# Pairwise dots of 32 features: the last two loads in parts of one unit, and six of the first group's row stores issued by GpSimd in pieces

**Profiler page.** One profiled execution on the slowest core, in us unless ns is written; L12 is line 12 of the kernel. 1 busy time (PEld: TensorE's weight loads), 2 busy tenths in 40 slices (PEclk: granted clock), 3 DMA queues, 4 the chain that ended last, 5 costly groups with the idle time before them and its releaser, 6 DMA issues.

```text
span 718.9 us, 36087 instructions
## 1 busy us (share of the span) xinstructions
PE 539.5 (75%) x16384; PEld 530.4 (74%) x16384; DVE 482.9 (67%) x1016; ACT 405.5 (56%) x1017; POOL 0.2 (0%) x4
## 2 busy tenths in 40 slices
PE   5677977787787786777877676977776778778775
PEld 5667977787777786777877676977776678778775
DVE  3456986586666685675775766766857657668665
ACT  3346865565555564564665655655646546557554
POOL 0000000000000000000000000000000000000000
PEclk9799999999999999998999999999999999989998
DMA  9999999999999999999999999999999999999996
GB/s 381 423 426 422 428 434 426 435 429 430 433 427 431 429 431 433 432 429 431 432 428 433 432 430 433 431 429 429 433 428 434 431 431 431 432 432 429 430 427 235
DMA packets 17394, 304.81 MB, mean 424 GB/s; under 512 B 3424, under 2 KB 3424, under 8 KB 4064
## 3 DMA queue, kind: packets, MB, share of 16 engines
q1 hardware_dynamic: 16800, 303.54, 98.9%
q10 hardware_dynamic: 576, 1.05, 0.4%
HBM read 268.44 MB, written 36.14 MB: 424 GB/s over the span
## 4 chain that ended last, share of the span: by engine, by line
DMA 70%; PE 26%; issue 2%; SPq 0%; ACT 0%; DVEq 0%; DVE 0%
DMA x<-later_x 70%; PE gram L101 26%; SPq L187 0%; DVEq L68 0%; DVE whole L128 0%; ACT packed L128 0%; ACT packed L130 0%
## 5 line engine op out<-in xcount | busy, mean ns | idle before, releaser
L101 PE MATMUL gram<-x 128*64 128x64 f32 x16384 | 539.5, 232 | 171.8 <-DMA x<-later_x 151.0
L101 PEld LDWEIGHTS gram<-x 128*64 128x64 f32 x16384 | 530.4, 148 | 180.7 <-issue 123.5
L128 DVE COPY packed<-gram 32x512 f32<-32x512 f32 x504 | 343.3, 681 | 228.4 <-PE gram L101 174.4
L128 ACT COPY packed<-gram 32x512 f32<-32x512 f32 x504 | 290.8, 577 | 303.8 <-PE gram L101 249.4
L130 DVE COPY packed<-gram 32x192 f32<-32x192 f32 x504 | 170.1, 338 | 0.0
L130 ACT COPY packed<-gram 32x192 f32<-32x192 f32 x504 | 154.7, 307 | 0.0
L128 DVE COPY whole<-gram 32x512 f32<-32x512 f32 x8 | 5.4, 681 | 1.4 <-PE gram L101 1.3
L128 ACT COPY whole<-gram 32x512 f32<-32x512 f32 x8 | 4.6, 578 | 2.4 <-PE gram L101 2.4
L128 ACT ACT_TABLE_LOAD x1 | 1.3, 1283 | 0.8 <-PEq L246 0.8
L246 POOL MEMSET const-uint8-127<- 128x1 uint8 x1 | 0.1, 102 | 0.0
L246 POOL MEMSET const-bfloat16-1.0<- 128x1 bf16 x1 | 0.1, 101 | 0.0
## 6 DMA issues: line engine op xcount, KB each, us to landing
x<-later_x SPq DMA_DIRECT2D x83, 3072.0 KB, 26.3
dots<-packed SPq DMA_DIRECT2D x52, 342.0 KB, 24.0
dots<-packed SPq DMA_DIRECT2D x52, 270.0 KB, 26.8
x<-first_x SPq DMA_DIRECT2D x4, 1024.0 KB, 7.9
x<-later_x SPq DMA_DIRECT2D x3, 1024.0 KB, 23.4
whole_dots<-whole ACTq DMA_DIRECT2D x4, 256.0 KB, 7.4
dots<-packed SPq DMA_DIRECT2D x4, 228.0 KB, 14.2
dots<-packed SPq DMA_DIRECT2D x4, 180.0 KB, 14.7
```

The source lines that it names most:

```text
L101: last = nc.tensor.matmul(own, x[:, b, cols], x[:, b, cols], start=True, stop=True)
L128: done = copy(to[:, 0:FOURS, :, :], dots)
```

**Old kernel.**

| what | value |
|---|---|
| time, median of 3 runs | 720.05 us (719.83 to 720.15) |
| time of the profiled execution | 720.72 us |
| its span | 718.9 us |
| PE busy | 539.5 us (75%) |
| DVE busy | 482.9 us (67%) |
| ACT busy | 405.5 us (56%) |
| POOL busy | 0.2 us |
| DMA queue q1 (loads and row stores) | 16800 packets, 303.54 MB, 98.9% of 16 engines' span |
| all transfers | 304.81 MB, mean 424 GB/s |
| chain that ended last | DMA x<-later_x 70%, PE gram L101 26%, issue 2% |

**Task.**

```python
def _L0_rec_ref(x):                      # x: (16384, 32, 128) float32
    dot = jnp.einsum('bnd,bmd->bnm', x, x)
    iu, ju = jnp.triu_indices(32, k=1)
    return dot[:, iu, ju]                # (16384, 496)
```

**Change tried.** The last two loads, not only the last, come in three parts of one unit, and the semaphores for the later parts exist for both ring places. Of the first group's eight row stores, SyncE keeps q = 6 and 7. Stores 0 to 5 go to GpSimd's DMA queue, which issues them all as soon as the first group is copied, as twice 14 pieces. A piece holds 4 or 8 of the 16 rows, and all columns, the first column alone, or all but the first. Counted in blocks of four rows, the sequence has a block of one column in places 1, 5, 9 and 13 of each 16. The data written are the same.

```diff
+PARTED_LOADS = 2
+EASED = [[0, 1, 2], [3, 4, 5]]
+PIECES = [(0, slice(0, 4), slice(0, None)), (0, slice(4, 8), slice(0, 1)), (0, slice(8, 16), slice(0, None)),
+          (0, slice(4, 8), slice(1, None)), (1, slice(0, 4), slice(0, 1)), (1, slice(0, 4), slice(1, None)),
+          (1, slice(4, 8), slice(0, None)), (1, slice(8, 12), slice(0, None)), (1, slice(12, 16), slice(0, 1)),
+          (1, slice(12, 16), slice(1, None)), (2, slice(0, 8), slice(0, None)), (2, slice(8, 12), slice(0, 1)),
+          (2, slice(12, 16), slice(0, None)), (2, slice(8, 12), slice(1, None))]
+EASED_STORES = len(EASED) * len(EASED[0])
...
-                    elif part == LOAD_RING - 1:
-                        pe.wait_ge(later_loaded[unit - 1], turn * 16 + 16)
+                    elif part in later_loaded:
+                        pe.wait_ge(later_loaded[part][unit - 1], turn * 16 + 16)
...
-            eng.wait_ge(stored[1], FOURS * 16)
+            eng.wait_ge(stored[1], (FOURS - EASED_STORES) * 16)
+            eng.wait_ge(eased_stored, len(EASED) * len(PIECES) * 16)
...
+        def windows(tiles, buffer, q, rows=slice(0, ROWS), cols=slice(0, None)):
+            begin = SHARED * q + 1
+            end = begin + (WINDOWS[q] if cols.stop is None else cols.stop)
+            return packed[q + rows.start * FOURS:q + (rows.stop - 1) * FOURS + 1:FOURS, buffer,
+                          (begin + cols.start) * tiles:end * tiles]
...
-                if n < LOADS - 1:
-                    load(n, slice(0, UNITS_PER_LOAD), x_loaded[n % LOAD_RING])
-                    if n % LOAD_RING == LOAD_RING - 1:
-                        for u in range(1, UNITS_PER_LOAD):
-                            sp.sem_inc(later_loaded[u - 1], 16)
+                part = n % LOAD_RING
+                if n < LOADS - PARTED_LOADS:
+                    load(n, slice(0, UNITS_PER_LOAD), x_loaded[part])
+                    for later in later_loaded.get(part, []):
+                        sp.sem_inc(later, 16)
                 else:
                     for u in range(UNITS_PER_LOAD):
-                        load(n, slice(u, u + 1), later_loaded[u - 1] if u else x_loaded[n % LOAD_RING])
+                        load(n, slice(u, u + 1), later_loaded[part][u - 1] if u else x_loaded[part])
...
                         if group == 0:
-                            store(0, FIRST_TILES, 1, q)
+                            if q not in sum(EASED, []):
+                                store(0, FIRST_TILES, 1, q)
...
+        @block.gpsimd
+        def _(pool):
+            wait_copied(pool, FIRST_UNITS)
+            for stores in EASED:
+                for n, rows, cols in PIECES:
+                    q = stores[n]
+                    to = rows_out(0, FIRST_TILES, q)[rows, cols.start * FIRST_TILES:(cols.stop or WINDOWS[q]) * FIRST_TILES]
+                    pool.dma_start(to, windows(FIRST_TILES, 1, q, rows, cols)).then_inc(eased_stored, 16)
```

More of the change, by code:

```diff
@@ L80, in pairwise_dots_kernel @@
         x_loaded = [sem(f"x_loaded{b}") for b in range(LOAD_RING)]
-        later_loaded = [sem(f"later_loaded{u}") for u in range(1, UNITS_PER_LOAD)]
+        later_loaded = {b: [sem(f"later_loaded{b}_{u}") for u in range(1, UNITS_PER_LOAD)]
+                        for b in range(LOAD_RING - PARTED_LOADS, LOAD_RING)}
         dots_ready = sem("dots_ready")
@@ L86, in pairwise_dots_kernel @@
         stored = [sem(f"stored{b}") for b in range(PACKS)]
+        eased_stored = sem("eased_stored")
         whole_stored = [sem(f"whole_stored{n}") for n in range(WHOLE_UNITS)]
@@ L152, in copy_all @@
                 copy_group(eng, copy, own, turn * GROUP_TURN + FIRST_UNITS, 0)
-                eng.wait_ge(stored[1], turn * FOURS * 16 + FOURS * 16)
+                eng.wait_ge(stored[1], turn * FOURS * 16 + (FOURS - EASED_STORES) * 16)
                 copy_group(eng, copy, own, turn * GROUP_TURN + FIRST_UNITS + UNITS_PER_GROUP, 1)
@@ L156, in copy_all @@
             copy_group(eng, copy, own, LAST_START - UNITS_PER_GROUP, 0)
-            eng.wait_ge(stored[1], (GROUP_TURNS + 1) * FOURS * 16)
+            eng.wait_ge(stored[1], ((GROUP_TURNS + 1) * FOURS - EASED_STORES) * 16)
             for n in range(LAST_UNITS):
@@ L170, in wait_copied, with rows_out @@
                 eng.wait_ge(copied[n], units + SLOTS)
+        def rows_out(first, tiles, q):
+            size = ROWS * WINDOWS[q] * tiles
+            to = out[bass.ds(first * TILE_SIZE + ROWS * sum(WINDOWS[:q]) * tiles, size)]
+            return to.rearrange("(p c) -> p c", p=ROWS)
+        def windows(tiles, buffer, q, rows=slice(0, ROWS), cols=slice(0, None)):
[3 more added lines that the diff above has]
+                          (begin + cols.start) * tiles:end * tiles]
         @block.vector
@@ L195, in store @@
             def store(first, tiles, buffer, q):
[L196 to L199, removed]
+                sp.dma_start(rows_out(first, tiles, q), windows(tiles, buffer, q)).then_inc(stored[buffer], 16)
             for u in range(SINGLES):
@@ L233, in _ @@
                 store(LAST_START * TILES_PER_UNIT, LAST_TILES, 1, q)
-            sp.wait_ge(stored[1], (GROUP_TURNS + 2) * FOURS * 16)
+            sp.wait_ge(stored[1], ((GROUP_TURNS + 2) * FOURS - EASED_STORES) * 16)
+            sp.wait_ge(eased_stored, len(EASED) * len(PIECES) * 16)
             sp.wait_ge(stored[0], (GROUP_TURNS + 1) * FOURS * 16)
```

**Outcome.** About level: a run takes 0.34% more time than it did.

The kernel became slower: 722.38 us (median of 7 runs, 722.22 to 723.26) against 719.92 us for the kernel before (7 runs, 719.50 to 720.49). The ratio is 1.0034, with a 95% interval of 1.0024 to 1.0045, so about 2.5 us were lost. The forecast was 716.8 us, 714.9 to 719.8.

What follows compares the result with a forecast made beforehand. The prediction took transfers to bound the kernel, with one late engine holding about 3 us of the end. Less 2.5 us for its relief and 0.75 us for the parted load, 720.05 us became 716.8 us, range 714.9 to 719.8.

Steps and rivals of the forecast that it cites:

- if the pieces fall on the engines in order, four engines to a block: Six early row stores: four engines get 8 columns instead of 106, 75 KB less each, an estimated 2.8 us less.
- that bytes taken off the late engine come off its end: End of the run: relieving the one late engine gives 2 to 2.8 us, if it is among the four.
- What bounds the end: From 715 to 718 us one engine in sixteen moves data alone; about 3 us of the end belong to it.
- the second term of the forecast: Parted last-but-one load: last matmuls and last store come up to 1.5 us sooner, perhaps half kept; 0.75 us in the sum.
- GpSimd's issuing lies early and off the path: GpSimd's issuing of the store pieces: claimed early and off the path; no time was put on it.
- The rival named for the other side: Every piece begins at the same engine; four engines carry 244 KB over their share, 9 us, giving 729 us; slower overall: 0.13.

**Why the prediction was wrong.**

**The main cause.** The kernel is 2.5 us slower because GpSimd's four-row pieces all go to one set of four DMA engines. Those four fall behind by 105 us into the run, never catch up, and deliver their part of the last x late. At the twelfth load four of its 16 completions stand 4.9 us behind the other twelve (110.6 against 105.7 us; before, all 16 lie within 1.8 us). At the last load the two slowest of the four complete at 708.7 and 709.5 us, later than any engine did before (707.0), and the span goes from 718.9 to 721.5 us. This was shown by changing the pieces: with whole stores of 16 rows from the same queue at the same time the kernel took 720.17 us (ratio 0.9996) and had no such group; with 24 equal pieces of four rows, which would load all engines alike if they were dealt in turn, the group was 7.6 us behind and the kernel took 724.95 us (1.0061).

**The late engine fell further back as well.** One engine is late in every kernel, and by its drift it is not among the four. Before, it ended 7.4 us behind the first completion of the last load; in the changed kernel it ended 10.9 us behind, at 710.0 us, the last of all. In the three kernels with a late group of four this was 10.9 to 11.8 us, in the five without it 6.9 to 7.9. Why a late group makes this engine later is not shown, nor which part of the 2.5 us comes in this way.

**The step that failed** is "if the pieces fall on the engines in order, four engines to a block". From it came the 75 KB and 2.8 us of relief for four engines. Four-row pieces do not move on to the next engines. Counted in columns, the 24 four-row pieces hold 280 per row place: 280 x 768 bytes = 215 KB, 8.0 us at 27 GB/s, on each of four engines, and the eight-row pieces some 28 KB on every engine. The 24 equal pieces of the experiment hold 424 columns, 326 KB, 12 us. The gaps of 4.9 and 7.6 us are 0.61 and 0.63 of those 8.0 and 12 us, so they keep the same proportion. About half of what is missing lies with the twelve: by the same estimate they had 2.0 us less to carry than an even share (28 KB of the six stores instead of 81 KB), but the last of them completed the twelfth load only 0.4 us sooner than the twelfth completion did before (105.7 against 106.1). The reason is not shown; the DMA share shows no idle engines there (0.97 to 1.04 from 95 to 120 us).

**A second step failed with it:** that bytes taken off the late engine come off its end. In the changed kernel this engine had an estimated 2.0 us less to carry than an even share, since it is one of the twelve, and it ended 3.0 us later than before (710.0 against 707.0). So even the relief that the pieces did give was worth nothing beside four late engines.

The Trainium skill, "DMA: Bandwidth & Descriptors", section "Why a DMA increments its semaphore by 16 and not by 1", says that a GpSimd transfer that uses fewer than 16 engines takes consecutive engines from a round-robin cursor. With a cursor that moves on by the engines used, the 24 equal pieces would have left no engine late; here four were, so the measurement decides against that for pieces of four rows. For pieces of eight rows it agrees: they left no group behind (106.1 us for both the 12th and the 13th completion).

**What bounds the end was read rightly.** One late engine works alone at the end. With the last-but-one load parted and nothing else changed, TensorE ended 1.5 us sooner (709.8 against 711.3 us), and still the DMA share was 0.06 to 0.07 from 714 to 718 us and the time 720.06 us (ratio 0.9997). That also judges the second term of the forecast, 0.75 us for the parted load: it measured nothing, because the term was priced on a path that the late engine outlasts.

**"GpSimd's issuing lies early and off the path" missed a wait.** VectorE and ScalarE may not write the buffer again until the last piece has landed, and they stood still for 14 to 15 us until 106 us. It is probably the lesser cause. With 24 equal four-row pieces the wait was 6.8 us, half as long, and the loss was 4.9 us, twice as large. With whole stores issued late the wait was 17.6 us, the completions were even in the profiled execution, and the kernel took 721.20 us (ratio 1.0014, 1.0004 to 1.0025). So about 1 us of the 2.5 may belong to the wait (0.3 to 1.8 by that interval); how much of it is in the changed kernel was not separated.

**The rival named for the other side was nearly the mechanism, at the wrong price.** It had every piece begin at the same engine and forecast 729 us. Its sum put all rows of the six stores on four engines. The change's own pieces would, by that rule, have put 280 columns of four-row pieces and 72 of eight-row pieces there: 270 KB, 189 KB over an even share, 7.0 us. Pieces of eight rows were spread evenly, which leaves 161 KB and 6.0 us. And the late engine of the kernel before had 3.4 us on the next (707.0 against 703.6 us at the last load), so by that reading lateness of other engines costs only what goes beyond that mark; the slowest of the four went 2.5 us beyond it (709.5 us).

What stays open: whether a change that spares the late engine and keeps the others even would bring the 2 to 2.8 us that were forecast. No kernel here did that.

**What to carry to other kernels.**

When a kernel is bound by transfers, compare the 16 completions of one load before reading anything into a mean DMA share: here a share of 1.01 (100 to 110 us) hid four engines that were 4.9 us behind. A transfer cut into pieces of few rows should not be assumed to spread over the engines; whole stores of 16 rows kept them even here, and cutting the same bytes into fours cost 0.6%. And before something is taken off a path, see whether another engine outlasts it: 1.5 us taken from TensorE's end were worth nothing here.

**What the runs showed of the hardware.**

- Four-row pieces from GpSimd loaded the same four engines, 24 pieces in a row (113.4 against 105.8 us at the twelfth load); eight-row pieces stayed even (106.1 for the 12th and the 13th completion). The reason for the difference was not found.
- One engine is late in every kernel here, also in the one before, which has no transfer from GpSimd. In the trace of before the last completion is 1.8 us behind the first at 105 us and 7.4 us at 700 us. From 319 to 409 us it grew by up to 0.16 us with a load that had row stores behind it (about 8.7 us apart) and by no more than 0.02 us with one that had none (about 7.3 us apart), so it seems to lose its time in the row stores. With a late group of four it loses more (10.9 to 11.8 us by the last load).
- The Trainium skill, "DMA: Bandwidth & Descriptors", section "Latency and other measured facts", says that two engines are usually slower than the others, and guesses at the rings of GpSimd's queue as the reason. The trace shows one engine late (703.6 us for the 15th completion, 707.0 for the 16th), and here it is late without any GpSimd transfer.
